# Routed rows in units of 128 instead of 256: 108 blocks for 120, with the passes and two shared blocks re-placed

## The chip, the cores and the metric

The kernel runs on one core of one Trainium2 chip. The metric is the device time of one execution in microseconds (us). An execution profiled by the hardware gives the trace.

## The reference

The input x has shape (32, 256, 128): 32 sequences of 256 tokens with 128 features, 8,192 tokens in all. The layer is a sandwich of a feed-forward part, attention, and the same feed-forward part again:

```python
x = x + 0.5 * ffn(layernorm(x), ...)
x = x + attn(layernorm(x), Wq, Wk, Wv, Wo)
x = x + 0.5 * ffn(layernorm(x), ...)
```

The feed-forward part is a mixture of 8 experts (128 to 512 to 128, with biases and GELU) of which each token takes the best two by a linear gate, weighted by a softmax over the two, plus a shared expert that every token takes:

```python
logits = xf @ gate_w + gate_b
top_w, top_i = jax.lax.top_k(logits, 2)
gw = jax.nn.softmax(top_w, axis=-1)
for e in range(8):
    h = gelu(xf @ w1[e] + b1[e])
    out = out + combine[:, e:e + 1] * (h @ w2[e] + b2[e])
shared = gelu(xf @ ws1 + bs1) @ ws2 + bs2
```

The attention forms a 128x128 matrix per sequence (a product of the token features with themselves, masked to 16 heads of 8, with a softmax) and applies it to the features, so it is a few small matrix products per sequence.

## The kernel before

**Blocks.** All expert work is cut into blocks of 512 rows. `up` (lines 650 to 662) multiplies the transposed rows in `xT` with w1 (as a bf16 high and low part: three matmuls per piece), ScalarE does the GELU (`gelus`, line 790), VectorE computes the low part of the result (`split_block`, line 1113, called gl below), and `down` (lines 664 to 685) multiplies with w2 (48 matmuls of 128 columns). A shared block ("S") belongs to one expert. A routed block ("R") consists of two units of 256 rows, and each unit belongs to one expert, which is read at run time: `look_up` reads the expert from `etab` and the row address from `rtab` into registers of SyncE, TensorE and ScalarE.

**Routing.** A chunk is 1,024 tokens. For each chunk GpSimd scatters the rows to their experts' stretches of a buffer in HBM (`scatter`, 16 indirect DMAs; "f" in `SENDS`), and after the expert work gathers the results of each token (`gather`, 16 indirect DMAs; "g"). Six groups of chunks are routed, and since counts are known only at run time, each group has a fixed number of blocks, enough for the worst case: 12 for two chunks, 20 for four, 88 in all, and 32 shared blocks beside them. When the last chunk of a group has its ranks, `table(j)` (lines 986 to 1041) on VectorE computes from the counts which expert and rows each unit has, and how gather addresses shift. SyncE then writes zero rows behind each expert's rows (`pad_slots`, line 404), waits for the scatters (`sent`) and issues one transposing DMA per unit.

**Order.** `ORDER` lists the blocks: shared of layer L=0, R0, R1, R2, shared of L=1 and half of L=2, R3, R4, R5, rest of the shared. Everything else is hung onto this sequence by hand. A step n runs `up(n+2)`, `parts(2n)`, `down(n+1)`, `parts(2n+1)` on TensorE, and correspondingly on the others: on VectorE `add_shared(n)` (where n is shared), `parts(2n)`, `split_block(n+2)`, `parts(2n+1)`; SyncE loads block n+5 in step n. So time is counted in half-steps h, and step n holds h=2n and h=2n+1. `START[L][s]` gives the half-step at which the pass of stage L over chunk s starts, and the plans give the offsets of its pieces. Stages 0 and 1 route for the first feed-forward part. Stages 2 and 3 (`MIDDLE`) combine the first part's results, do the attention and route for the second part: combine at +0 and +1, `stats0` +2, `norm0` +3, `gram` +5, `ga` +6 and so on to `slots`, `count` and, if the chunk closes a group, `table` at +20. Stages 4 and 5 combine the last results (+0, +1), and `STORE_AT` says when the chunk is stored. Scatters and gathers run on GpSimd in the order of `SENDS`: scatter (3,3), then the eight gathers of stages 4 and 5 stand at its end. A gather for pass k waits until pass k-2 is combined, because `yg` has two buffers.

Of the kernel before, what the change touches and what calls it, by code (L numbers as in the profile page):

```python
# [14 lines left out]
P = 128  # L15
# [10 lines left out]
BT = 4  # L26
BLOCK = BT * P
UT = 2
UNIT = UT * P
UNITS = BT // UT  # L30
# [12 lines left out]
ORDER = (("S", 0, 0, 8), ("R", 0), ("R", 1), ("R", 2), ("S", 1, 0, 8), ("S", 2, 0, 4), ("R", 3), ("R", 4),  # L43
# [3 lines left out]
START = ((-12, -8, -4, 0), (10, 18, 26, 34), (49, 63, 75, 87), (112, 124, 136, 148), (186, 193, 201, 209), (217, 224, 231, 238))  # L47
# [16 lines left out]
STORE_AT = ((196, 203, 222, 226), (230, 234, 240, 246))  # L64
# [8 lines left out]
def macaron_block(nc, x, wq, wk, wv, wo, gate_w, gate_b, w1, b1, w2, b2, ws1, bs1, ws2, bs2, out):  # L73
# [11 lines left out]

    group_tokens = [count * CHUNK for _, _, count in GROUPS]
# [3 lines left out]
    SPARE = [b * UNITS - r for b, r in zip(NB, RT)]  # L90
    base, first_unit, rows = [], [], 0
    for j in range(len(GROUPS)):
        base.append(rows)
        first_unit.append(sum(NB[:j]) * UNITS)
        rows += experts * CAP[j] + UNIT
    SHARED_ROWS = rows
    XROWS = SHARED_ROWS + 4 * PER_GROUP * CHUNK
    NU = sum(NB) * UNITS
    RTM = max(RT)
# [11 lines left out]
    with ExitStack() as ctx:  # L111
# [40 lines left out]
        tri = sb("tri", [1, experts, experts])  # L152
        nidx = sb("nidx", [1, RTM])
        zero = sb("zero", [P, UT, 2 * P], BF16)
# [33 lines left out]
        posge = sb("posge", [P, PER_GROUP * K2, experts])  # L188
        shift = sb("shift", [P, PER_GROUP * K2])
        hop = sb("hop", [P, experts])  # L190
# [24 lines left out]
        nb_i = sb("nb_i", [P, experts], I32)  # L215
        nb = sb("nb", [P, experts])
        cumm = sb("cumm", [1, experts, experts])
        cum = sb("cum", [1, experts])
# [80 lines left out]
        def routed(n):  # L299
            return BLOCKS[n][0] == "R"  # L300
# [10 lines left out]
        def unit_of(n, h):  # L311
            return first_unit[BLOCKS[n][1]] + BLOCKS[n][2] * UNITS + h

        def landed(n):
            return sum(16 * (UNITS if routed(m) else 1) for m in range(n % RING, n + 1, RING))
# [41 lines left out]
        def _(sp):  # L357
# [18 lines left out]
            def load_block(n):  # L376
# [9 lines left out]
                else:  # L386
# [53 lines left out]
            def parts(h):  # L440
                for L, s, at in due(h):
                    if "share" in at:
                        store_shared(L, s)
                        shared_out.add((L, s))
                        if (L, s) == (0, 0):
# [33 lines left out]
        def _(pool):  # L479
# [24 lines left out]
            put(pool.memset(etab[:, :], SH))  # L504
# [52 lines left out]
        def _(pe):  # L557
# [186 lines left out]
        def _(act):  # L744
# [46 lines left out]
            def gelus(n):  # L791
                es = [look_up(act, etab, unit_of(n, h), SH) for h in range(UNITS)] if routed(n) else [SH]
# [64 lines left out]
        def _(dve):  # L857
# [128 lines left out]
            def table(j):  # L986
# [3 lines left out]
                rt = RT[j]  # L990
                start = ecap[CAP[j]]
                rows = slice(first_unit[j] + SPARE[j], first_unit[j] + SPARE[j] + rt)
                if j == 0:
# [9 lines left out]
                step(dve.tensor_scalar(nb_i[:, :], cnt_i[:, :], UNIT.bit_length() - 1, None, ALU.arith_shift_right))  # L1003
                settle()
                step(dve.tensor_copy(nb[:, :], nb_i[:, :]))
                settle()
                step(dve.tensor_tensor(cumm[:, :, :], tri[:, :, :], bc(nb[0:1, :], experts), ALU.mult))
                settle()
                step(dve.reduce_sum(cum[:, :], cumm[:, :, :], AX.X))
                settle()  # L1010

                step(dve.tensor_tensor(le[:, 0:rt, :], bc(cum[:, :], rt), nidx[:, 0:rt].unsqueeze(2).to_broadcast([1, rt, experts]),
                                       ALU.is_le))
                settle()
                step(dve.reduce_sum(en[:, 0:rt], le[:, 0:rt, :], AX.X))
                step(dve.tensor_tensor(le2[:, 0:rt, :], le[:, 0:rt, :], bc(nb[0:1, :], rt), ALU.mult))
                settle()
                step(dve.reduce_sum(cp[:, 0:rt], le2[:, 0:rt, :], AX.X))
                step(dve.tensor_scalar(ok[:, 0:rt], en[:, 0:rt], float(experts), float(UNIT), ALU.is_lt, ALU.mult))
                settle()  # L1020
                step(dve.tensor_tensor(bi[:, 0:rt], nidx[:, 0:rt], cp[:, 0:rt], ALU.subtract))
                settle()
                step(dve.tensor_tensor(bo[:, 0:rt], bi[:, 0:rt], ok[:, 0:rt], ALU.mult))
                step(dve.tensor_scalar(ro[:, 0:rt], en[:, 0:rt], float(CAP[j]), float(base[j]), ALU.mult, ALU.add))
                step(dve.tensor_copy(etab[:, rows], en[:, 0:rt]))
                settle()
                step(dve.tensor_tensor(rtab[:, rows], ro[:, 0:rt], bo[:, 0:rt], ALU.add))

                step(dve.memset(hop[:, 0:1], float(SPARE[j] * UNIT)))
# [159 lines left out]
```

## Time and profile before

| | us |
|---|---|
| median of 3 runs | 896.84 |
| lowest, highest | 894.21, 900.23 |
| the profiled execution | 896.83 |
| its span, first to last instruction | 895.1 |
| mean granted TensorE clock in the span | 0.969 of full speed |

The span is what the trace covers; 1.7 us of the profiled execution's time lie outside it. In the trace, PE is TensorE's matmuls, PEld its weight loads, DVE VectorE, ACT ScalarE, POOL GpSimd and SP SyncE. A "q" behind an engine marks what its sequencer does itself, such as reading a register. Matmuls are pipelined, so the pace of starts says more than the duration of one.

### The profile page before, as it was taken

How to read it: one execution, taken by the hardware profiler on the slowest of the kernel's cores; microseconds unless marked ns; L12 is line 12 of the kernel's file. 1: busy time of each engine (PE TensorE's matmuls, PEld its weight loads, DVE VectorE, ACT ScalarE, POOL GpSimd, SP SyncE). 2: the span in 40 equal slices, each digit the busy share in tenths (PEclk: the TensorE clock that was granted, in tenths of full speed). 3: DMA queues.
4: the chain of work that ended last, by engine and by line, in shares of the span. 5: the costliest groups of instructions: out<-in, count | busy, mean ns of one | idle time of the engine just before them, and what ended most of it. 6: DMA issues, size and time to landing. Idle time of an engine off the chain costs nothing.

```text
span 895.1 us, 29025 instructions
## 1 busy us (share of the span) xinstructions
PE 810.6 (91%) x9547; PEld 716.5 (80%) x9578; DVE 686.2 (77%) x2142; ACT 546.6 (61%) x1256; POOL 540.4 (60%) x543
## 2 busy tenths in 40 slices
PE   2558899999999899999998999988999999999995
PEld 2346589999999898989766789888898898998774
DVE  6875987877876978788689799887876656666885
ACT  3545568668665867666644577755767665666441
POOL 3577715557774767342677753763070777777775
PEclk9968999999999999999999999999999999999998
DMA  7945425567756644535353435553445667895542
GB/s 222 287 125 133 127 59 131 134 159 172 160 132 149 137 116 93 142 79 119 101 123 110 115 77 125 117 125 92 91 129 134 139 154 153 182 180 145 139 121 86
DMA packets 232793, 118.89 MB, mean 133 GB/s; under 512 B 141583, under 2 KB 223310, under 8 KB 232654
## 3 DMA queue, kind: packets, MB, share of 16 engines
q1 hardware_dynamic: 216270, 83.44, 39.3%
q0 software_dynamic: 16384, 33.59, 15.7%
q8 instruction: 88, 1.44, 0.7%
q14 instruction: 51, 0.42, 0.2%
HBM read 25.99 MB, written 59.51 MB: 96 GB/s over the span
## 4 chain that ended last, share of the span: by engine, by line
PE 64%; DVE 14%; ACT 8%; issue 6%; POOL 5%; DMA 2%; SPq 1%; ACTq 0%; POOLq 0%; DVEq 0%
PE yps L682 9%; PE yps L683 8%; PE yps L684 8%; PE hps L660 8%; PE hps L661 8%; PE hps L659 8%; ACT xn L764 3%; PE c L627 3%; PE c L594 3%; POOL yg L544 3%; DVE gl L1113 3%; ACT g L800 3%; PE yps L674 2%; POOL slots_in L530 2%; PE c L621 2%
## 5 line engine op out<-in xcount | busy, mean ns | idle before, releaser
L800 ACT ACTIVATE g<-hps,b1t 128x256 f32<-128x256 f32 (+1 forms) x832 | 350.3, 520 | 118.6 <-PE hps L661 116.5
L530 POOL DMA_INDIRECT slots_in<-xhl,idx x256 | 265.9, 1039 | 255.0 <-DVE idx L974 144.0
L1113 DVE TENSOR_TENSOR gl<-g 128x512 bf16<-128x512 f32 x480 | 315.5, 692 | 110.4 <-ACT g L800 98.0
L682 PE MATMUL yps<-w2h,g 128*128 (+1 forms) x1920 | 333.1, 221 | 2.4 <-DVE gl L1113 2.3
L684 PE MATMUL yps<-w2h,gl 128*128 (+1 forms) x1920 | 332.6, 221 | 0.0
L683 PE MATMUL yps<-w2l,g 128*128 (+1 forms) x1920 | 332.6, 221 | 0.0
L544 POOL DMA_INDIRECT yg<-slots_out,gix x256 | 265.7, 1038 | 90.6 <-issue 77.4
L660 PE MATMUL hps<-xT,w1h 128*128 128x256 bf16 (+1 forms) x832 | 245.3, 295 | 2.2 <-issue 0.5
L661 PE MATMUL hps<-xT,w1l 128*128 128x256 bf16 (+1 forms) x832 | 245.3, 295 | 0.0
L659 PE MATMUL hps<-xT,w1h 128*128 128x256 bf16 (+1 forms) x801 | 233.0, 291 | 3.8 <-issue 1.9
L682 PEld LDWEIGHTS yps<-w2h,g 128*128 128x128 bf16 x1920 | 189.6, 99 | 8.2 <-DVE gl L1113 3.8
L683 PEld LDWEIGHTS yps<-w2l,g 128*128 128x128 bf16 x1920 | 189.7, 99 | 4.9 <-issue 0.5
L684 PEld LDWEIGHTS yps<-w2h,gl 128*128 128x128 bf16 x1920 | 189.4, 99 | 0.0
L809 ACT ACTIVATE yout<-yps 128x512 f32<-128x512 f32 x88 | 52.6, 597 | 137.3 <-PE yps L684 132.8
L659 PEld LDWEIGHTS hps<-xT,w1h 128*128 (+1 forms) x832 | 83.1, 100 | 28.3 <-issue 8.8
L661 PEld LDWEIGHTS hps<-xT,w1l 128*128 (+1 forms) x832 | 82.6, 99 | 25.8 <-issue 3.6
L660 PEld LDWEIGHTS hps<-xT,w1h 128*128 (+1 forms) x832 | 82.4, 99 | 20.8 <-issue 3.0
L764 ACT ACTIVATE xn<-X,nmr,rstd 128x128 f32<-128x128 f32 x192 | 76.5, 486 | 34.4 <-DVE nmr L913 32.7
L1053 DVE SCALAR_TENSOR_TENSOR X<-yg,wts,X 128x128 f32<-128x128 f32 x256 | 70.0, 346 | 3.5 <-DMA yg<-slots_out,gix 1.9
L587 PE MATMUL c<-idf,xn 128*128 128x128 f32 x192 | 29.6, 295 | 30.7 <-ACT xn L764 29.9
L587 PEld LDWEIGHTS c<-idf,xn 128*128 128x128 f32 x192 | 23.0, 151 | 33.4 <-ACT xn L764 17.1
L594 PEld LDWEIGHTS c<-gw,xnT 128*128 128x128 f32 x256 | 36.1, 225 | 15.2 <-ACT xnT L776 13.8
(140 smaller groups left out, 679.3 us busy)
## 6 DMA issues: line engine op xcount, KB each, us to landing
slots_out<-yout SPq DMA_DIRECT2D x88, 256.0 KB
slots_in<-xhl SPq DMA_DIRECT2D x16, 512.0 KB
slots_in<-zero SPq DMA_DIRECT2D x54, 128.0 KB
X<-in_L_attn_x_dram SPq DMA_DIRECT2D x8, 512.0 KB, 4.9
wst<-in_L_ffn_w_dram SPq DMA_DIRECT2D x16, 256.0 KB, 4.6
slots_in<-xhl,idx POOLq DMA_INDIRECT x256
yg<-slots_out,gix POOLq DMA_INDIRECT x256
out_dram<-X SPq DMA_DIRECT2D x32, 128.0 KB
```

The source lines that it names most:

```text
L530: pool.indirect_dma_start(xbuf[:, :], bass.IndirectOffsetOnAxis(idx[:, f % 2, a:a + 1], 0), xhl[:, f % 2, a % TILES, :], None).then_inc(sc ...
L544: pool.indirect_dma_start(yg[:, k % 2, a, :], None, ybuf[j][:, :], bass.IndirectOffsetOnAxis(gix[:, c, a:a + 1], 0))\
L659: pe.matmul(bank[:, own], at_expert(w1h, e, cols), xT[:, slot, 0, own], start=True, stop=False)
L660: pe.matmul(bank[:, own], at_expert(w1h, e, cols), xT[:, slot, 1, own], start=False, stop=False)
L661: last = pe.matmul(bank[:, own], at_expert(w1l, e, cols), xT[:, slot, 0, own], start=False, stop=True)
L682: pe.matmul(bank[:, t, :], gh, at_expert(w2h, e, cols), start=False, stop=False)
L683: pe.matmul(bank[:, t, :], gh, at_expert(w2l, e, cols), start=False, stop=False)
L684: last = pe.matmul(bank[:, t, :], gl[:, g, j, t * P:(t + 1) * P], at_expert(w2h, e, cols), start=False, stop=j == HC - 1 and t == BT - 1)
L764: last = act.activation(xn[:, g, t, :], X[:, c * TILES + t, :], ACT.Identity, bias=nmr[:, g, t:t + 1], scale=rstd[:, g, t:t + 1])
L800: last = act.activation(g32[:, n % 2, j, own], hps[j][:, own], ACT.Gelu, bias=b1t[:, bass.ds(e * HC + j, 1)])
L1053: step(dve.scalar_tensor_tensor(xc, yg[:, k % 2, ch * TILES + t, :], wts[:, ch, bass.ds(c * TILES + t, 1)], xc, ALU.mult, ALU.add))
L1113: dve.tensor_tensor(gl[:, g, j, :], g32[:, g, j, :], top_half(g32[:, g, j, :]), ALU.subtract).then_inc(lo_done, 1)
```

## The change

The unit becomes 128 rows, so an expert's share is rounded up to 128 rows instead of 256 and the worst case needs fewer blocks: 10 for a group of two chunks and 18 for one of four, 76 routed and 108 in all. Each expert's rows are taken in pairs (256 rows, one entry, one transposing DMA) as before, and an odd last unit of 128 is an entry of its own. The pairs fill the blocks from the front; the last two blocks of each group have four entries each ("mixed" blocks), which hold either pairs split in two or the odd units, filled from the end. `entries(n)` gives a block's table entries: two, or four for a mixed one. `up`, `down` and `gelus` are unchanged in text, but in a mixed block they run over four experts with 128 rows each. `table` computes pairs and odd units separately, merges them with a minimum, and corrects gather addresses at 16 bounds instead of 8. Zero rows behind an expert are 128 instead of 256. Blocks (1,0) and (1,1) of the shared ones move between R1 and R2. Starts of stages 2 to 5 and the stores come earlier.

```diff
-UT = 2
-UNIT = UT * P
-UNITS = BT // UT
+UNIT = P
+PAIR = 2 * UNIT
+PAIRS = BLOCK // PAIR
+UNITS = BLOCK // UNIT
-ORDER = (("S", 0, 0, 8), ("R", 0), ("R", 1), ("R", 2), ("S", 1, 0, 8), ("S", 2, 0, 4), ("R", 3), ("R", 4),
+ORDER = (("S", 0, 0, 8), ("R", 0), ("R", 1), ("S", 1, 0, 2), ("R", 2), ("S", 1, 2, 8), ("S", 2, 0, 4), ("R", 3), ("R", 4),
          ("R", 5), ("S", 2, 4, 8), ("S", 3, 0, 8))
-START = ((-12, -8, -4, 0), (10, 18, 26, 34), (49, 63, 75, 87), (112, 124, 136, 148), (186, 193, 201, 209), (217, 224, 231, 238))
+START = ((-12, -8, -4, 0), (10, 18, 26, 34), (46, 60, 72, 84), (106, 118, 130, 142), (172, 177, 182, 190), (195, 200, 204, 210))
-STORE_AT = ((196, 203, 222, 226), (230, 234, 240, 246))
+STORE_AT = ((180, 186, 202, 204), (206, 210, 214, 220))
...
+    ODD_BLOCKS = experts // UNITS
+    NP = [b * PAIRS for b in NB]
+    LONE = ODD_BLOCKS * UNITS
+    ALONE = [(b - ODD_BLOCKS) * PAIRS for b in NB]
...
-        def unit_of(n, h):
-            return first_unit[BLOCKS[n][1]] + BLOCKS[n][2] * UNITS + h
+        def entries(n):
+
+            _, j, i = BLOCKS[n]
+            pure = NB[j] - ODD_BLOCKS
+            if i < pure:
+                return [first_entry[j] + i * PAIRS + h for h in range(PAIRS)]
+            return [first_entry[j] + ALONE[j] + (i - pure) * UNITS + h for h in range(UNITS)]
...
-                    for h in range(UNITS):
-                        row = look_up(sp, rtab, unit_of(n, h), XROWS - UNIT)
-                        sp.dma_start_transpose(xT[:, slot, :, h * UNIT:(h + 1) * UNIT], xbuf[bass.ds(row, UNIT), :])\
+                    own = entries(n)
+                    span = BLOCK // len(own)
+                    for h, at in enumerate(own):
+                        row = look_up(sp, rtab, at, XROWS - PAIR)
+                        sp.dma_start_transpose(xT[:, slot, :, h * span:(h + 1) * span], xbuf[bass.ds(row, span), :])\
                             .then_inc(block_in[slot], 16)
...
-                return [look_up(pe, etab, unit_of(n, h), SH) for h in range(UNITS)]
+                return [look_up(pe, etab, at, SH) for at in entries(n)]
...
+                step(dve.tensor_tensor(by_two(etab[:, mixed]), twice(en[:, alone:np_]), by_two(en[:, np_:rt]), ALU.min))
...
-                step(dve.tensor_tensor(posge[:, 0:n, :], allpos.unsqueeze(2).to_broadcast([P, n, experts]), bc(start[:, :], n), ALU.is_ge))
-                settle()
-                step(dve.tensor_tensor(posge[:, 0:n, :], posge[:, 0:n, :], bc(hop[:, :], n), ALU.mult))
+                step(dve.tensor_tensor(posge[:, 0:n, :], allpos.unsqueeze(2).to_broadcast([P, n, 2 * experts]), all_of(bounds[:, :, :]),
+                                       ALU.is_ge))
+                settle()
+                step(dve.tensor_tensor(posge[:, 0:n, :], posge[:, 0:n, :], all_of(hop[:, :, :]), ALU.mult))
```

Counted from the diff, `table` has 24 computing instructions before (memsets aside) and 42 after.

## Rows read from the trace of the kernel before

**Rows 1.** The page: busy time, share of the span and instructions of each engine.

```profile
PE 810.6 (91%) x9547; PEld 716.5 (80%) x9578; DVE 686.2 (77%) x2142; ACT 546.6 (61%) x1256; POOL 540.4 (60%) x543
```

**Rows 2.** Timeline of GpSimd: start us, us, engine line op (first, last of 144).

```profile
692.23 0.96 POOL L530 DMA_INDIRECT slots_in<-xhl,idx  x1 [21.50 <-DVE idx L974]
...
886.67 0.94 POOL L544 DMA_INDIRECT yg<-slots_out,gix  x1 [0.30 <-issue]
```

**Rows 3.** Lines 544 and 1113, 692 to 888 us: duration ns min/median/max, first and last start.

```profile
L544 POOL DMA_INDIRECT yg<-slots_out,gix x128: 940/947/3417, 713.5 to 886.7; - x128
...
L1113 DVE TENSOR_TENSOR gl<-g x136: 677/692/749, 698.0 to 879.2; 128x512 bf16<-128x512 f32 x136
```

**Rows 4.** The chain that ended last, its final pieces: start us, us, what.

```profile
886.67 2.48 DMA yg<-slots_out,gix
889.17 2.19 DVE X L1053 x8
```

**Rows 5.** Line 674, once per shared block, 823 to 879 us.

```profile
L674 PE MATMUL yps<-b2rep,sel x11: 381/381/381, 823.4 to 878.3; 96*128 96x512 bf16 x11
```

**Rows 6.** Timeline of TensorE: `ga` of stage 2 (four) and stage 3 (first three).

```profile
262.14 0.33 PE L627 MATMUL c<-wkT,gram 128*128 128x128 f32 x1
314.90 0.44 PE L627 MATMUL c<-wkT,gram 128*128 128x128 f32 x2
362.89 0.44 PE L627 MATMUL c<-wkT,gram 128*128 128x128 f32 x2
411.29 0.44 PE L627 MATMUL c<-wkT,gram 128*128 128x128 f32 x2
495.91 0.38 PE L627 MATMUL c<-wkT,gram 128*128 128x128 f32 x2
541.37 0.50 PE L627 MATMUL c<-wkT,gram 128*128 128x128 f32 x3
587.44 0.39 PE L627 MATMUL c<-wkT,gram 128*128 128x128 f32 x2
```

**Rows 7.** Timeline of VectorE: first and last of the third `table`, then gl.

```profile
225.81 0.17 DVE L996 COPY cnt<-c 128x8 f32<-128x8 f32 x1 [0.76 <-PE c L613]
...
232.23 0.23 DVE L1040 TENSOR_TENSOR gix<-pos,shift 128x64 int32<-128x64 f32 x1
232.37 0.69 DVE L1113 TENSOR_TENSOR gl<-g 128x512 bf16<-128x512 f32 x1
```

**Rows 8.** VectorE's groups by form: busy us, mean ns.

```profile
L917 DVE TENSOR_TENSOR xhl<-xn,xhl 128x1024 bf16<-128x1024 f32 x16 | 19.5, 1222 | 6.1 <-ACT xhl L772 6.1
L1035 DVE TENSOR_TENSOR posge<-posge,hop 128x256 f32<-128x256 f32 x4 | 1.7, 426 | 0.1
L1035 DVE TENSOR_TENSOR posge<-posge,hop 128x512 f32<-128x512 f32 x2 | 1.4, 692 | 0.1
```

**Rows 9.** Timeline of VectorE from the first combine of stage 3.

```profile
475.69 2.19 DVE L1053 SCALAR_TENSOR_TENSOR X<-yg,wts,X 128x128 f32<-128x128 f32 x8
477.80 2.49 DVE L1113 TENSOR_TENSOR gl<-g 128x512 bf16<-128x512 f32 x4
...
487.96 0.17 DVE L913 SCALAR_TENSOR_TENSOR nmr<-mv,rstd 128x8 f32<-128x8 f32 x1
```

**Rows 10.** Timeline of VectorE: `idx` of chunk (2,3) and of chunk (3,1).

```profile
461.00 0.18 DVE L974 TENSOR_SCALAR idx<-pos 128x16 int32<-128x16 f32 x1
...
593.03 0.17 DVE L974 TENSOR_SCALAR idx<-pos 128x16 int32<-128x16 f32 x1
```

**Rows 11.** Timeline of TensorE: it waits behind the fifth `table`.

```profile
607.69 0.58 PE L627 MATMUL c<-watt,prob 128*128 128x128 f32 x1 [5.49 <-DVE prob L1097]
```

**Rows 12.** Windows: length, busy us of PE, PEld, DVE, ACT, POOL, granted clock, DMA.

```profile
362.90:411.30 48.40, 46.43 (x553) 43.19 (x550) 39.94 (x138) 33.08 (x81) 16.75 (x16) 0.96 0.43 102
541.40:587.40 46.00, 44.40 (x551) 42.16 (x550) 40.23 (x141) 33.52 (x84) 30.28 (x30) 1.00 0.56 124
```

**Rows 13.** TensorE's sequencer in one routed block, 236.85 to 242.5 us.

```profile
L659 PEldq FUSED_REGOPS  x8: 46/46/46, 237.0 to 238.6; - x8
L682 PEldq ALU_OP  x8: 32/32/32, 239.3 to 241.3; - x8
L334 PEldq TENSOR_LOAD <-etab x2: 295/364/432, 241.6 to 242.1; - x2
```

**Rows 14.** Timeline of the weight loads of one `down`: two, 26 loads apart.

```profile
240.42 0.10 PEld L683 LDWEIGHTS yps<-w2l,g 128*128 128x128 bf16 x1
...
241.87 0.10 PEld L682 LDWEIGHTS yps<-w2h,g 128*128 128x128 bf16 x1
```

**Rows 15.** Scatter (2,3) as a group of line 530, 465 to 488.3 us.

```profile
L530 POOL DMA_INDIRECT slots_in<-xhl,idx x16 | 18.5, 1157 | 4.9 <-issue 4.9
```

**Rows 16.** Timeline of SyncE where R2 opens: zero rows, then transposes.

```profile
258.80 6.29 SPq L408 DMA_DIRECT2D slots_in<-zero  x8
267.81 7.05 SPq L394 DMA_TRANSPOSE xT<-slots_in  x4
```

More of the change, by code:

```diff
@@ L187, in macaron_block @@
         pos = sb("pos", [P, PER_GROUP, K2])
-        posge = sb("posge", [P, PER_GROUP * K2, experts])
+        posge = sb("posge", [P, PER_GROUP * K2, 2 * experts])
         shift = sb("shift", [P, PER_GROUP * K2])
-        hop = sb("hop", [P, experts])
+        hop = sb("hop", [P, experts, 2])
+        bounds = sb("bounds", [P, experts, 2])
         gix = sb("gix", [P, chunks, K2], I32)
@@ L214, in macaron_block @@
         cnt_i = sb("cnt_i", [P, experts], I32)
[L215 to L218, printed above, removed]
+        nb_i = sb("nb_i", [P, 2, experts], I32)
+        nb = sb("nb", [P, 2, experts])
+        cumm = sb("cumm", [P, 2, experts, experts])
+        more = sb("more", [1, experts])
+        odds = sb("odds", [P, experts])
+        span = sb("span", [P, experts])
+        rowe = sb("rowe", [1, RTM])
+        rowh = sb("rowh", [1, LONE // 2, 2])
+        cum = sb("cum", [P, 2, experts])
         le = sb("le", [1, RTM, experts])
@@ L309, in opens_group @@
             return n < TOTAL and routed(n) and BLOCKS[n][2] == 0
-        def unit_of(n, h):
-            return first_unit[BLOCKS[n][1]] + BLOCKS[n][2] * UNITS + h
+        def entries(n):
[4 more added lines that the diff above has]
+            return [first_entry[j] + ALONE[j] + (i - pure) * UNITS + h for h in range(UNITS)]
         def landed(n):
-            return sum(16 * (UNITS if routed(m) else 1) for m in range(n % RING, n + 1, RING))
+            return sum(16 * (len(entries(m)) if routed(m) else 1) for m in range(n % RING, n + 1, RING))
         def stores_until(r, slot):
@@ L791, in gelus @@
             def gelus(n):
-                es = [look_up(act, etab, unit_of(n, h), SH) for h in range(UNITS)] if routed(n) else [SH]
+                es = [look_up(act, etab, at, SH) for at in entries(n)] if routed(n) else [SH]
                 span = BLOCK // len(es)
@@ L1025, in table @@
-                step(dve.tensor_copy(etab[:, rows], en[:, 0:rt]))
                 settle()
-                step(dve.tensor_tensor(rtab[:, rows], ro[:, 0:rt], bo[:, 0:rt], ALU.add))
-                step(dve.memset(hop[:, 0:1], float(SPARE[j] * UNIT)))
-                step(dve.tensor_scalar(hop[:, 1:experts], nb[:, 0:experts - 1], float(UNIT), -float(CAP[j]), ALU.mult, ALU.add))
+                step(dve.tensor_tensor(rowe[:, 0:rt], ro[:, 0:rt], bo[:, 0:rt], ALU.add))
+                settle()
@@ new lines, in table, with twice, by_two @@
+                alone = ALONE[j]
+                at = first_entry[j]
+                mixed = slice(at + alone, at + alone + LONE)
+                def twice(values):
+                    return values.unsqueeze(2).to_broadcast([1, LONE // 2, 2])
+                def by_two(values):
+                    return values.rearrange("a (q h) -> a q h", h=2)
+                step(dve.tensor_copy(etab[:, at:at + alone], en[:, 0:alone]))
+                step(dve.tensor_copy(rtab[:, at:at + alone], rowe[:, 0:alone]))
@@ new lines, in table @@
+                step(dve.tensor_tensor(by_two(etab[:, mixed]), twice(en[:, alone:np_]), by_two(en[:, np_:rt]), ALU.min))
+                step(dve.tensor_tensor(rowh[:, :, :], twice(rowe[:, alone:np_]), second[:, :, :], ALU.add))
+                settle()
+                step(dve.tensor_tensor(by_two(rtab[:, mixed]), rowh[:, :, :], by_two(rowe[:, np_:rt]), ALU.min))
+                step(dve.tensor_copy(bounds[:, :, 0], start[:, :]))
+                step(dve.scalar_tensor_tensor(bounds[:, :, 1], pairs, float(PAIR), start[:, :], ALU.mult, ALU.add))
```

78 lines of the change are left out of this document (50 added, 28 removed).

## The prediction

> **What bounds the kernel now.** I read the page's busy shares first. TensorE's matmuls are busy for 91% of the span [rows 1], which suggests that twelve blocks less mean twelve blocks' time less. A shared block costs 54.9 us / 10 = 5.49 us where nothing else runs [rows 5], so that would be 66 us. The chain that ended last says otherwise: it ends in the last gather's landing and the last combine [rows 4], not in a matmul. The timeline of GpSimd shows why. From 692.23 us on it issues 144 indirect DMAs (scatter (3,3), then the eight gathers of stages 4 and 5) without a pause until 887.6 [rows 2]. A median one is 0.947 us and 0.30 us of issue lie before each, so 144 take 180 us at the least; they took 195.4 [rows 2, 3]. Nothing in this run of sends waits for a block. So the kernel has two parts: up to 692.2 TensorE and VectorE share the path in lockstep, and from there GpSimd alone sets the end: 692.2 + 195.4 + 7.5 (landing, last combine, last store) = 895.1.
>
> Scatter (3,3) can't start before its `idx`, which stands at START[3][3] + 20: half-step 168 before, 162 after. The chip sees only three blocks less up to there, whatever the total. That is the frame of my sum. Of the 12 blocks, nine disappear where TensorE has time to spare.
>
> **The change, part by part.** (a) Six half-steps less before scatter (3,3), 2.75 us each [rows 5]: -16.5 us. Three are dropped before stage 2, three before stage 3.
>
> (b) The table grows by 18 instructions. Small ones follow one another in 0.08 to 0.2 us; taking 0.15, that is 2.7 us. In a group of four chunks the three `posge` instructions go from 512 to 1,024 elements, 0.69 to 1.22 us by the nearest row: 1.6 us; with longer sums, 4.6 us in all. In a group of two, 256 to 512 (0.43 to 0.69): 3.8 us in all [rows 8]. The third table took from 225.81 to 232.4 [rows 7] and would end at 237.0. Behind it on VectorE stand, now two half-steps later, gl (2.5), and then pass (2,0), which started five half-steps later before: combine, gl, combine, `stats0`. From the first combine to the end of the norm's factors took 12.4 us [rows 9]; less one 0.7 us `add_shared`, which this place lacks, 11.7. Then 3.4 us of `norm0` and 4.4 us of `gram` and `up` lie before `ga`. (487.96 to 495.91 in [rows 6, 9] is 8.0.) So `ga` starts at 237.0 + 2.5 + 11.7 + 7.8 = 259.0, against 262.1 before [rows 6]. The dropped half-steps promised 8.2 us and give 3.1: +5.1. Gather (2,0) is landed by about 242, before its second combine at 244, so it is not what waits.
>
> (c) Stage 2 moves from odd to even starts. In stage 3, which had even ones, `ga` to `ga` takes 45.5 and 46.1 us; in stage 2, 48.0 and 48.4 for the same 12 half-steps, and 52.8 for 14, which would be 51 at stage 3's pace [rows 6]. Part of this is the clock: 0.96 of full speed in the one window, 1.00 in the other [rows 12]. I take the whole: -6. Ends: 0 and -6.
>
> (d) The fourth table (chunk (2,3)) stood five half-steps before pass (3,0), now two. Before, `idx` to `ga` took 461.0 to 495.9, 34.9 us [rows 6, 10]. After, VectorE has one after another: 2.2 us to the count, 6.6 + 4.6 of table, 2.5 of gl, 0.7 of `add_shared`, 12.4 to the factors [rows 9], then 7.9: 36.9. So instead of -8.2 this place gives +2.0: +10.2.
>
> (e) The fifth table (chunk (3,1)) stands as before in front of pass (3,2)'s softmax, and TensorE waited 5.5 us behind it [rows 11]. Its 3.8 us more come on top: +3.8.
>
> (f) Mixed blocks. The matmuls cost nothing: 24 of 256 columns become 48 of 128, and 128-column ones with their own load run at 1.45 / 26 = 0.056 us each [rows 14], so 2.7 us against 2.6. But TensorE's sequencer computes a weight address per expert and piece: eight groups in `up` take 0.23 us each, eight in `down` 0.2 to 0.3, two reads of `etab` 0.84 [rows 13]. This all fits in 5.5 us, barely. A mixed block doubles it: 1.8 + 1.7 + 0.3 + 0.85 more, less 0.5 of slack: about 4.2 us over, at 9.7 us. Eight mixed blocks lie before scatter (3,3): 33.6 us at full price, the upper end. Most is covered by other matmuls of the passes: a step there averages 46 / 6 = 7.7 us [rows 6], and only the middle step of a pair of mixed blocks carries both doubled halves. I take 2 us per pair at R2 and R3, 2.5 at R0, 0.5 at R1, which falls into the wait of (b): +7. Lower end 0.
>
> By the Trainium skill, "TensorE: Matmul & The Clock Gate", section "Back-to-back issue gap", 128-column matmuls with their loads sustain about 81 ns each; the rows show 56. By the page eight mixed `up`s would cost 8 x 48 x 0.025 = 10 us more, and the result would be about 908.
>
> (g) In the last part, the excess of 195.4 over 180 us goes with the blocks beside it: 136 gl, 34 blocks [rows 3], 0.45 us each. After there are 26: -3.6. (h) Two `add_shared` now come behind the last combine: +1.4.
>
> SyncE's queue: zero rows are half as long but as many; 176 register reads and transposes stay 176, four in a mixed block, of half size, where two transposes took 3.5 us [rows 16] in a block of 5.5. They stay hidden. ScalarE's GELUs in 128 columns: about 1 us more per mixed block on an engine at 61% [rows 1]: hidden; without cover it would be 8.
>
> **Sum.** -16.5 + 5.1 - 6 + 10.2 + 3.8 + 7 = +3.6 at scatter (3,3); -3.6 + 1.4 behind it: +1.4. Span 895.1 + 1.4 = 896.5, and with the 1.7 us outside it 898.2, from a profiled execution of 896.83 that is the median of the runs (896.84).
>
> **The rivals.** *Faster: VectorE swallows the tables.* It is busy for 77% [rows 1], so the squeezes (b) and (e) may vanish: 8.9 us. At (d) something else would then wait: scatter (2,3) takes 18.5 + 4.9 = 23.4 us [rows 15], and two transposes and landing some 7 more [rows 16], so R3's first `up` starts no earlier than `idx` + 31; only about 2 us of (d) come back. That gives 898.2 - 11 = 887, and 880 if the mixed blocks are covered as well. Against it: [rows 11] show TensorE waiting behind a table already. Chance 0.22.
>
> *Slower: the sequencer's work on mixed blocks is not covered.* At the full 4.2 us it gives 898.2 - 7 + 33.6 = 925; from 1.8 us per block (14.6 for the eight, 7.6 over what I took) it ends above 905.8. For it: a normal block's sequencer work already fills 5.5 us [rows 13]. Against it: pass steps are longer. Chance 0.25.
>
> *The whole 66 us.* It would need the last 144 sends to stop being the bound. They can't start before the `idx` of half-step 162 and take at least 180 us. TensorE, from the same moment, waits some 25 us until R5's first rows are there (scatter (3,3), then transposes), then has 22 blocks of 5.5 us and two mixed ones' excess, 129 us: about 155 in all. It is done some 37 us before GpSimd, so nothing it saves there shows. Chance below 0.02. The same sum says that the blocks don't overtake the sends as the new bound.
>
> **How the numbers follow.** The likeliest case, chance 0.52, is 898.2, with a range of its own of 889 to 906. The 8-in-10 range takes in both rivals' nearer parts: 882 to 913. A measurement of this kernel can tell about 1% from no change, 888 to 906: faster 0.22, same 0.53, slower 0.25.
>
> **What would show it.** Right: 144 sends without a pause to the end, in about 192 us, starting at 690 to 700; TensorE done before them, waiting for VectorE at the combines in the last 100 us; tables of 9 to 11 us; `idx` (2,3) to `ga` (3,0) about 37 us; `ga` to `ga` in stage 2 about 46 us; steps with mixed blocks of 9 to 10 us outside passes (R4, R5). Wrong: pauses in the sends for `combined` or a store; a start of scatter (3,3) before 685 (VectorE had slack) or after 705 (the sequencer).

## The result, and the profile after

The changed kernel takes 910.59 us (median of 4 runs) against 895.92 us, a ratio of 1.0152 (95% interval 1.0123 to 1.0181): slower by 1.5%. 545 fewer recorded matmuls (9,002 for 9,547) and 34 us less of busy TensorE brought no time back.

| | before | after |
|---|---|---|
| profiled execution, us | 896.83 | 910.63 |
| span, us | 895.1 | 908.9 |
| `idx` of chunk (3,3) | 691.3 | 704.0 |
| the 144 sends behind it | 195.4 | 194.7 |
| last send's end to the end of the span | 7.5 | 9.2 |

The page of the changed kernel, busy time by engine (as [rows 1]):

```profile
PE 777.0 (85%) x9002; PEld 676.7 (74%) x9002; DVE 671.5 (74%) x2202; ACT 516.8 (57%) x1244; POOL 542.4 (60%) x538
```

TensorE's idle time rose by more than its busy time fell. The timeline of GpSimd, first and last of the 144 sends, and the last pieces on the other engines (as [rows 2, 4]):

```profile
704.98 0.96 POOL L553 DMA_INDIRECT slots_in<-xhl,idx  x1 [21.23 <-DVE idx L997]
...
898.70 0.94 POOL L567 DMA_INDIRECT yg<-slots_out,gix  x1 [0.30 <-issue]
901.22 2.19 DVE L1114 SCALAR_TENSOR_TENSOR X<-yg,wts,X 128x128 f32<-128x128 f32 x8 [7.39 <-DMA yg<-slots_out,gix]
903.98 1.29 DVE L1129 SCALAR_TENSOR_TENSOR X<-yps,X 128x512 f32<-128x512 f32 x2 [0.57 <-DVE X L1114]
905.30 1.79 SPq L443 DMA_DIRECT2D out_dram<-X  x4
```

The sends run without a pause again and set the end again. VectorE waits longer for them (7.39 us before the last combine, 1.86 in the kernel before), and the two `add_shared` (1.29 us) stand behind it. The difference of 13.8 us in the span is therefore almost all (12.7) in the 704.0 for 691.3. The timeline of TensorE gives `ga` of stages 2 and 3 (as [rows 6]):

```profile
266.57 0.50 PE L650 MATMUL c<-wkT,gram 128*128 128x128 f32 x3
320.04 0.50 PE L650 MATMUL c<-wkT,gram 128*128 128x128 f32 x3
365.69 0.50 PE L650 MATMUL c<-wkT,gram 128*128 128x128 f32 x3
415.22 0.55 PE L650 MATMUL c<-wkT,gram 128*128 128x128 f32 x3
499.35 0.50 PE L650 MATMUL c<-wkT,gram 128*128 128x128 f32 x3
544.95 0.61 PE L650 MATMUL c<-wkT,gram 128*128 128x128 f32 x4
590.93 0.50 PE L650 MATMUL c<-wkT,gram 128*128 128x128 f32 x3
655.08 0.50 PE L650 MATMUL c<-wkT,gram 128*128 128x128 f32 x3
```

Most intervals are within 1 us of before or shorter (45.7 for 48.0). Two stand out: 49.5 us to the fourth, where R2's mixed blocks lie, and 64.2 us to the eighth for 54.4, where the fifth table and R3's mixed blocks lie. TensorE's wait in this last interval, from its timeline (as [rows 11]), and the third table on VectorE (as [rows 7]):

```profile
614.70 2.08 PE L650 MATMUL c<-watt,prob 128*128 128x128 f32 x8 [9.00 <-DVE prob L1158]
```

```profile
230.00 0.17 DVE L1018 COPY cnt<-c 128x8 f32<-128x8 f32 x1 [0.71 <-PE c L636]
...
241.24 0.23 DVE L1101 TENSOR_TENSOR gix<-pos,shift 128x64 int32<-128x64 f32 x1
```

The wait is 9.0 us for 5.5 and the table 11.5 us for 6.6, within 0.3 us of what the prediction had. The windows of the intervals between `ga` 2, 3, 4 and between 7, 8 (columns as [rows 12]):

```profile
320.00:365.70 45.70, 44.28 (x543) 42.11 (x542) 36.86 (x124) 32.99 (x82) 33.07 (x32) 1.00 0.53 123
365.70:415.20 49.50, 47.37 (x599) 44.88 (x598) 41.14 (x144) 34.31 (x93) 16.52 (x16) 0.97 0.40 103
590.90:655.10 64.20, 51.69 (x603) 47.33 (x602) 49.12 (x188) 35.03 (x97) 18.66 (x18) 0.89 0.35 91
```

With mixed blocks TensorE is busier (47 to 52 us for 44), and from within the 9 us wait on part of the interval ran at the lower of the clock's two levels (1.2 of 2.4 GHz): 0.89 granted, 0.97 before.

A mixed pair is best seen in R5, where no pass runs beside it. TensorE's timeline of line 697, which opens each `down`, and its sequencer's address work in the `up` between (line 682, as [rows 13]):

```profile
778.12 0.38 PE L697 MATMUL yps<-b2rep,sel 96*128 96x256 bf16 x2
...
785.97 0.41 PE L697 MATMUL yps<-b2rep,sel 96*128 96x256 bf16 x2
...
793.84 0.60 PE L697 MATMUL yps<-b2rep,sel 96*128 96x128 bf16 x4
...
803.51 0.39 PE L697 MATMUL yps<-b2rep,sel 96*128 96x128 bf16 x4
```

```profile
L682 PEldq FUSED_REGOPS  x16: 46/46/46, 789.7 to 793.4; - x16
```

Steps of 7.9, 7.9 and 9.7 us where a block has 5.5, so 8.9 us more for the pair, and sixteen address groups at 0.25 us each: the sequencer takes 3.9 us for an `up` that the array could do in 2.7. The 9.7 also has a wait of 2.1 us for gl in it, and a granted clock of 0.82.

### The profile page after: what moved, and what is told of

It reads as the page before. It is cut to its first block, busy times and chain, and to the rows that moved or that the text cites. A ratio compares the mean times of both kernels' runs of the same rounds, so it can differ in the third digit from the quotient of the medians.

```text
span 908.9 us, 27875 instructions
## 1 busy us (share of the span) xinstructions
PE 777.0 (85%) x9002; PEld 676.7 (74%) x9002; DVE 671.5 (74%) x2202; ACT 516.8 (57%) x1244; POOL 542.4 (60%) x538
## 4 chain that ended last, share of the span: by engine, by line
PE 51%; POOL 14%; DVE 13%; issue 10%; ACT 6%; SPq 2%; DMA 2%; ACTq 0%; POOLq 0%; DVEq 0%
POOL yg L567 11%; PE hps L682 7%; PE yps L706 6%; PE yps L705 6%; PE yps L707 6%; PE hps L683 6%; PE hps L684 6%; PE c L650 3%; PE c L617 3%; ACT xn L787 3%; POOL slots_in L553 3%; DVE gl L1174 2%; PE c L610 2%; ACT g L823 2%; SPq L417 2%
## 5 line engine op out<-in xcount | busy, mean ns | idle before, releaser
L823 ACT ACTIVATE g<-hps,b1t 128x256 f32<-128x256 f32 (+2 forms) x832 | 328.4, 502 | 154.1 <-PE hps L684 152.5
L1174 DVE TENSOR_TENSOR gl<-g 128x512 bf16<-128x512 f32 x432 | 282.3, 690 | 91.6 <-ACT g L823 86.9
L705 PE MATMUL yps<-w2h,g 128*128 (+1 forms) x1728 | 313.7, 225 | 23.2 <-DVE gl L1174 23.1
L706 PE MATMUL yps<-w2l,g 128*128 (+1 forms) x1728 | 313.1, 225 | 0.1
L707 PE MATMUL yps<-w2h,gl 128*128 (+1 forms) x1728 | 313.0, 225 | 0.0
L682 PE MATMUL hps<-xT,w1h 128*128 128x256 bf16 (+2 forms) x832 | 236.2, 284 | 16.5 <-issue 11.3
L683 PE MATMUL hps<-xT,w1h 128*128 128x256 bf16 (+2 forms) x832 | 234.5, 282 | 0.0
L684 PE MATMUL hps<-xT,w1l 128*128 128x256 bf16 (+2 forms) x832 | 233.8, 281 | 0.0
L705 PEld LDWEIGHTS yps<-w2h,g 128*128 128x128 bf16 x1728 | 174.6, 101 | 30.2 <-DVE gl L1174 19.9
L706 PEld LDWEIGHTS yps<-w2l,g 128*128 128x128 bf16 x1728 | 174.8, 101 | 5.3 <-issue 0.4
L832 ACT ACTIVATE yout<-yps 128x512 f32<-128x512 f32 x76 | 45.6, 600 | 137.6 <-PE yps L707 123.1
L682 PEld LDWEIGHTS hps<-xT,w1h 128*128 (+1 forms) x832 | 82.8, 100 | 49.1 <-issue 23.0
L697 PE MATMUL yps<-b2rep,sel 96*128 96x256 bf16 (+2 forms) x208 | 43.1, 283 | 10.4 <-DVE X L1129 10.4
L610 PEld LDWEIGHTS c<-idf,xn 128*128 128x128 f32 x192 | 23.0, 151 | 33.2 <-ACT xn L787 17.0
```

The source lines that it names most:

```text
L610: last = pe.transpose(bank[:, t, :], xn[:, n % 2, h * HALF + t, :], idf[:, :])
L682: pe.matmul(bank[:, own], at_expert(w1h, e, cols), xT[:, slot, 0, own], start=True, stop=False)
L683: pe.matmul(bank[:, own], at_expert(w1h, e, cols), xT[:, slot, 1, own], start=False, stop=False)
L684: last = pe.matmul(bank[:, own], at_expert(w1l, e, cols), xT[:, slot, 0, own], start=False, stop=True)
L705: pe.matmul(bank[:, t, :], gh, at_expert(w2h, e, cols), start=False, stop=False)
L706: pe.matmul(bank[:, t, :], gh, at_expert(w2l, e, cols), start=False, stop=False)
```

## The experiments

The times at which the first blocks run vary between executions of identical code: `idx` (1,3) stood at 221.3 us in the kernel before, at 223.1 in e10 and at 217.2 in e12, which are the same up to there. Part of this is the clock. Each of the three passes from `idx` (1,0) to (1,3) takes either 25.8 to 26.2 us, at a granted clock of 1.00, or 27.4, at 0.94, in all three runs. So I count from `idx` (1,3) on. From there to `idx` (3,3): 469.9 us before, 478.9 after. In the table, i3 is `idx` (1,3), and g21 to g24, g31 to g34 are `ga` of chunks (2,0) to (3,3):

| | i3-g21 | g21-g24 | g24-idx(2,3) | idx(2,3)-g31 | g31-g33 | g33-g34 | g34-idx(3,3) | sum |
|---|---|---|---|---|---|---|---|---|
| before | 40.8 | 149.2 | 49.7 | 34.9 | 91.5 | 54.4 | 49.4 | 469.9 |
| after | 41.5 | 148.6 | 49.0 | 35.1 | 91.6 | 64.2 | 48.9 | 478.9 |
| e1 | 37.1 | 145.0 | 48.4 | 35.1 | 91.5 | 57.7 | 49.1 | 463.8 |
| e2 | 37.6 | 145.0 | 48.4 | 35.9 | 91.4 | 63.3 | 49.0 | 470.6 |
| e5 | 41.4 | 148.2 | 49.0 | 35.1 | 91.5 | 62.0 | 49.2 | 476.4 |
| e4 | 40.3 | 148.2 | 49.1 | 35.2 | 91.5 | 60.4 | 49.1 | 473.7 |
| e6 | 45.3 | 150.4 | 49.7 | 39.2 | 91.6 | 60.7 | 49.3 | 486.3 |
| e11 | 38.2 | 152.4 | 49.0 | 33.2 | 96.4 | 60.4 | 48.8 | 478.4 |

**e1: the mixed blocks' price.** On TensorE and ScalarE:

```diff
-                return [look_up(pe, etab, at, SH) for at in entries(n)]
+                return [look_up(pe, etab, at, SH) for at in entries(n)[::len(entries(n)) // 2]]
...
-                es = [look_up(act, etab, at, SH) for at in entries(n)] if routed(n) else [SH]
+                es = [look_up(act, etab, at, SH) for at in entries(n)[::len(entries(n)) // 2]] if routed(n) else [SH]
```

> The changed kernel, but TensorE and ScalarE treat a mixed block as two pairs: they read two entries of etab instead of four and work in 256 columns. The rows are loaded as before, in four pieces. (The second and fourth unit get the wrong expert where they differ, so this leaves the choice of two units in a mixed block out.) Theory S (the mixed blocks cost time because TensorE's sequencer computes twice as many addresses): the eight mixed blocks before scatter (3,3) lose their excess, read from the changed kernel's steps as about 4.8 us at R0, 4.1 at R2, 5.6 at R3 and about 1 at R1; idx of (3,3) moves from 704.0 to about 689, the time from 910.6 to about 895. Rival V (VectorE's tables set the loss, mixed blocks only share the place): idx (3,3) stays above 700, the time falls by under 4 us.

Measured: 891.97 us, ratio to before 0.9960 (0.9927 to 0.9993), 18.6 us less than the changed kernel; 15.1 us of it between `idx` (1,3) and `idx` (3,3): 4.4 at R1, 4.3 at R2, 6.4 at R3. So without the mixed blocks' form the change would have been level or slightly faster, and V as the rival falls. R0's mixed pair lies between `idx` (1,1) and (1,2), in these windows (the changed kernel, then e1):

```profile
167.60:199.30 31.70, 28.88 (x379) 25.21 (x378) 20.76 (x69) 21.43 (x64) 16.53 (x16) 1.00 0.62 151
171.00:198.40 27.40, 27.06 (x332) 25.36 (x330) 20.68 (x68) 19.34 (x49) 16.46 (x16) 0.94 0.68 156
```

That is 4.3 us, though e1 ran there at the lower granted clock. So all four pairs cost something, 19.4 us by this count.

**e2: TensorE's half alone, with its matmuls left in 128 columns.**

```diff
-                return [look_up(pe, etab, at, SH) for at in entries(n)]
+                own = entries(n)
+                found = [look_up(pe, etab, at, SH) for at in own[::len(own) // 2]]
+                return [e for e in found for _ in range(len(own) // 2)]
```

> The changed kernel, but TensorE reads only two entries of etab for a mixed block and uses each expert twice: still 48 matmuls of 128 columns in up, but half the reads and half the addresses. ScalarE keeps four entries. (Two of the four units get the wrong expert on TensorE.) Theory S: as e1_mixed_as_pairs, within 2 us, about 896, since matmul form and ScalarE's sixteen GELUs are free. Rival M (the 128-column matmuls with their own weight loads are what costs, or ScalarE): the time stays within 3 us of the changed kernel's 910.6.

Measured: 900.23 us (1.0028 to 1.0086 of before), 10.4 less than the changed kernel. At R1 and R2 the gain of e1 is there within 0.5 us (37.6 and 145.0): the 128-column form is free there, the reads and addresses are what costs. An `up` of a mixed block takes 2.6 us there for the changed kernel's 3.7 to 4.3. At R3 almost nothing is gained (63.3 for 64.2), which no theory had. Much of this is the clock. The windows from the end of TensorE's 9 us wait to g34, for the changed kernel, e1 and e2:

```profile
614.70:655.10 40.40, 37.26 (x419) 33.94 (x420) 29.13 (x108) 24.79 (x70) 3.36 (x3) 0.90 0.35 87
606.60:640.60 34.00, 32.40 (x368) 30.80 (x369) 27.38 (x101) 22.67 (x55) 4.53 (x3) 0.94 0.36 95
604.20:643.70 39.50, 36.26 (x418) 35.23 (x419) 29.03 (x108) 24.89 (x70) 4.53 (x3) 0.84 0.33 88
```

e2 had the lowest granted clock of the three, 0.84, and its second mixed `up` took 4.6 us there (629.9 to 634.5 us, granted 0.54) where its other ones at a granted clock of 1.00 took 2.6 to 2.7. Time multiplied by granted clock gives an estimate of what a window would take at full clock; it fits the passes of 27.4 us at 0.94 and 25.8 at 1.00. It gives 36.4, 32.0 and 33.2 us: of the mixed form's 4.4 us at full clock, TensorE's half takes 3.2. Whether the clock fell by chance or because ScalarE still had its four entries, no run shows.

**e5: ScalarE's half alone** (the second hunk of e1 only).

> The changed kernel, but only ScalarE treats a mixed block as two pairs: two reads of etab and eight GELUs of 256 columns instead of four and sixteen of 128. TensorE keeps its four entries. (Two of the four units get the wrong bias where experts differ, so their choice on ScalarE is left out.) Runs so far: with both engines at two entries the time fell 18.6 us, with TensorE alone 10.4. Theory A (ScalarE's part is a cost of its own, at R3's pair inside the passes): idx (3,3), counted from idx (1,0), comes 4 to 7 us earlier than in the changed kernel, nearly all of it between ga (3,2) and ga (3,3); the time is about 905. Rival (the two costs overlap: ScalarE's only shows once TensorE's is gone, since TensorE is late anyway): within 2 us of 910.6.

Measured: 908.93 us, 1.7 less than the changed kernel, and the runs overlap; in the trace i3 to `idx` (3,3) takes 2.5 us less, 2.2 of it at R3. As measured, TensorE's half alone gives 0.9 us at R3, ScalarE's alone 2.2, and both together, with the 256-column form, 6.4. That looks like two engines that cover each other, but e5's window behind the wait (38.2 us) had a granted clock of 0.94, and by the same estimate is 35.9 us at full clock for the changed kernel's 36.4: ScalarE's half alone is worth some 0.5 us, and most of the 2.2 is clock. At R1 and R2 it is TensorE alone.

**e3: what binds the last part.** The last twelve shared blocks are left out of the changed kernel:

```diff
-          ("R", 5), ("S", 2, 4, 8), ("S", 3, 0, 8))
+          ("R", 5))
```

> The changed kernel without its last twelve shared blocks (those behind R5), so their contribution to the output is left out; stores don't wait for them. Theory P (from scatter (3,3) on GpSimd's 144 sends alone set the end): sends start at the same time, need 190 to 194.6 us, and the end moves only by the missing adds behind the last combine: 903 to 909 us. Rival T (TensorE's blocks still bind the last part): 12 x 5.5 = 66 us less, about 845.

Measured: 898.13 us. Its timeline of GpSimd has the first and last of the 144 sends, and that of TensorE its last matmul:

```profile
701.81 0.96 POOL L554 DMA_INDIRECT slots_in<-xhl,idx  x1 [21.91 <-DVE idx L998]
...
887.92 0.94 POOL L568 DMA_INDIRECT yg<-slots_out,gix  x1 [0.30 <-issue]
```

```profile
801.96 0.22 PE L708 MATMUL yps<-w2h,gl 128*128 x1
```

TensorE is idle for the last 94 us and the time moves by 12 us, not 66: theory P holds and T falls. But it moved more than P said: the sends took 187.1 us for 194.7, which is 0.63 us less per block left out, they started 3.2 us sooner, and the end behind them is 1.7 us shorter without the adds.

**e4: table half a step later.**

```diff
-              rank=19, take_ranks=20, slots=20, weights=20, count=20, table=20, share=17)
+              rank=19, take_ranks=20, slots=20, weights=20, count=20, table=21, share=17)
```

> The changed kernel, table of stages 2 and 3 one half-step later (+21 for +20), so on VectorE it stands behind the gl of its step and not in front of it. Theory V: gl of that block goes ahead of the 9 to 11 us of table, TensorE's wait in front of the softmax at chunk (3,1) (step of 17.0 us, 8.85 idle) shrinks by 2 to 4 us, the one at chunk (2,3) by 2 to 3; idx (3,3) comes about 5 us earlier, the time about 905. Rival S (tables don't cost, mixed blocks do), or the wait only moves to the next gl: within 1.5 us of the changed kernel.

Measured: 907.56 us, 3.0 less, with runs that overlap (903.86 to 909.91 against 906.61 to 910.85); `idx` (3,3) comes 5.2 us earlier, counted from `idx` (1,3), of which 3.8 at the fifth table, 1.2 at the third, nothing at the fourth. The trace bears out theory V at two of the three places.

**e6: the tables' price in the kernel before.** Scratch work in every table:

```diff
+                settle()
+                for k in range(18):
+                    step(dve.tensor_tensor(spare[:, k % 2, :], start[:, :], nb[:, :], ALU.add))
+                    if k % 2:
+                        settle()
+                for k in range(3):
+                    step(dve.tensor_tensor(wide[:, 0:n, :], posge[:, 0:n, 0:6], posge[:, 0:n, 0:6], ALU.add))
+                    settle()
```

> The kernel before with every table made longer by 18 small and three wide VectorE instructions that write to scratch tiles nobody reads, about 4 to 5 us each. Theory V (the longer tables cost by themselves): in the old places only the one at chunk (3,1) stands in TensorE's way, 4 to 5 us; the others have five half-steps before the next pass: idx (3,3) 4 to 7 us later, the time about 901. Rival F (VectorE swallows them everywhere, 77% busy): within 1.5 us of before's 896. Rival B (each of the three tables between chunk (1,3) and chunk (3,1) is paid in full): 13 us, 909.

Measured: 913.90 us (1.0167 to 1.0212 of before). Tables grew by 3.8 to 4.5 us; the path grew by 4.5 at the third, 4.3 at the fourth and 6.3 at the fifth. Rival B holds: they are paid in full and more, also where five half-steps lie between them and the next pass. The wait behind the fifth, from the waits of 594 to 656 us:

```profile
PE c L629 <- DVE prob L1107: 9.3, 1, 9.3
```

**e7: a shared block between the two mixed ones.**

```diff
-ORDER = (("S", 0, 0, 8), ("R", 0), ("R", 1), ("S", 1, 0, 2), ("R", 2), ("S", 1, 2, 8), ("S", 2, 0, 4), ("R", 3), ("R", 4),
-          ("R", 5), ("S", 2, 4, 8), ("S", 3, 0, 8))
+ORDER = (("S", 0, 0, 8), ("R", 0, 0, 9), ("S", 1, 0, 1), ("R", 0, 9, 10), ("R", 1, 0, 9), ("S", 1, 1, 2), ("R", 1, 9, 10),
+         ("R", 2, 0, 17), ("S", 1, 2, 3), ("R", 2, 17, 18), ("S", 1, 3, 8), ("S", 2, 0, 4),
...
```

> The changed kernel with one shared block placed between the two mixed blocks of each group, taken from the next shared ones; the block count, the passes' half-steps and the table stay, nothing is left out. A shared block needs no address work. Theory S: the sequencers' double work of one mixed block is then spread over a block that has none, and most of the excess before scatter (3,3) goes, 8 to 14 us: time about 899, range 896 to 903. Rival (each mixed block costs by itself wherever it stands, for example since each doubled half is longer than its step): within 3 us of 910.6.

Measured: 912.24 us. From `idx` (1,3) to `idx` (3,3) it takes 476.9 us, 2.0 less (3.3 less at R1, 2.2 at R3, but 2.3 more around R2 and 1.1 more behind R3), and its sends take 199.6 us for 194.7. The rival holds: a mixed block costs beside a shared block too. The longer sends are a matter of a few: six of the 144 take 2.9 to 3.4 us, in the changed kernel four take 2.9 to 3.2, in the kernel before one takes 3.4 and one 1.8. The first of the changed kernel's four, from GpSimd's timeline, and what VectorE's has then:

```profile
782.17 2.89 POOL L567 DMA_INDIRECT yg<-slots_out,gix  x1 [0.30 <-issue]
781.76 2.49 DVE L1174 TENSOR_TENSOR gl<-g 128x512 bf16<-128x512 f32 x4
```

Each of these twelve sends begins 0.41 to 0.42 us behind the start of a VectorE instruction that others follow without a gap (four gl among them in all but the 1.8), and in the changed kernel each ends 0.8 us behind the last of the four gl. Many other sends begin within such runs at another offset and take 0.94 to 1.5 us. So a shift of some tenths of a microsecond between the two engines seems to decide; that VectorE's run is the cause is inferred, since no run moved it alone.

**e8: e7 with table at +21.**

> e7_mixed_apart with table one half-step later as in e4_tables_at_21. If the two costs are of different places they add: e7's time less 3 to 5 us, about 895, level with the kernel before. If the table's place only mattered because TensorE's sequencer was late as well, it is e7's time within 1 us.

Measured: 911.15 us. That is 1.1 less than e7, and the runs overlap. The fifth table's interval falls to 59.6, but `idx` (2,3) to g31 rises to 36.8. They don't add.

**e9: three half-steps given back.**

```diff
-... (106, 118, 130, 142), ...
+... (109, 121, 133, 145), ...
```

> The changed kernel with stage 3 three half-steps later: starts 109, 121, 133, 145 for 106, 118, 130, 142. This undoes the second of the two squeezes and puts stage 3 on odd starts. From the traces so far the three half-steps saved 4.2 us of 8.2 there (idx (2,3) to ga (3,0): 39.2 with long tables in the old places, 35.0 in the new). Theory V: idx (2,3) to ga (3,0) is about 39, so +4. Theory C (odd starts cost 2 us per pass, through the order on VectorE and TensorE's clock): ga to ga in stage 3 about 48 for 45.7 and 45.9. Both: about +8, 919. If neither (the three half-steps are worth nothing and parity nothing): 911.

Measured: 922.02 us. `idx` (2,3) to g31 takes 41.5 us, 6.5 more; the next two passes 46.6 and 48.3 for 45.6 and 46.0, the first at a granted clock of 1.00, the second at 0.96; the one behind the fifth table 58.8 for 64.2, and g34 to `idx` (3,3) 53.0 for 48.9. So the squeezed half-steps were worth having, and odd starts cost on the passes without a table: 1.0 us at full clock, 2.3 with the lower one. Counted from `idx` (1,3) it is 8.5 us, the time rose by 11.4.

**e11: table cut in two.** Everything from `bounds` on becomes a function of its own:

```diff
+AIM_AT = (-3, 5, 54, 114, 148, 166)
...
+                settle()
+                dve.sem_inc(table_ready, 1)
+
+            def aim(j):
...
+                for j, at_h in enumerate(AIM_AT):
+                    if at_h == h:
+                        aim(j)
```

> The changed kernel with table cut in two: what the loads need (etab, rtab, zero rows) stays at +20; what only the gathers need (bounds, hop, the three wide instructions, gix) runs later, at half-steps 54, 114, 148 and 166 for groups 2 to 5, in steps where TensorE had no idle time, and gathers wait for it by a semaphore of its own. All work is done. Theory V (each table between chunk (1,3) and chunk (3,1) is paid in full where it stands): 5 to 6 us less at group 2, 5 to 6 at group 3, 4 to 5 at group 4, if the second halves are free where they now stand: idx (3,3) 14 us earlier, time about 897, range 894 to 902. Rival (VectorE's total work on the path counts, wherever it stands): within 3 us of 910.6.

Measured: 910.59 us, the changed kernel's time. Each place of a table gives something, though less than theory V had (3.3 us at the third, 1.9 at the fourth, 3.7 at the fifth, 8.9 together), and the second halves are paid where they now stand: g21 to g24 rises by 3.8 us, g31 to g33 by 4.8. The rival holds.

**e10: the kernel before on even starts.**

```diff
-... (49, 63, 75, 87), ...
+... (48, 62, 74, 86), ...
```

> The kernel before with stage 2 one half-step earlier and so on even starts: 48, 62, 74, 86 for 49, 63, 75, 87. Nothing else. Theory C (even starts make a pass 2 us shorter): ga to ga in stage 2 about 51, 46, 46 for 52.8, 48.0, 48.4; idx (3,3) about 5 us earlier, the time about 891. Rival (the shorter interval in the changed kernel comes from its other blocks): intervals unchanged within 1 us, time 896 within 2.

Measured: 891.23 us, ratio 0.9938 (0.9912 to 0.9964). Its `ga` of stage 2:

```profile
260.33 0.50 PE L627 MATMUL c<-wkT,gram 128*128 128x128 f32 x3
313.61 0.50 PE L627 MATMUL c<-wkT,gram 128*128 128x128 f32 x3
359.18 0.50 PE L627 MATMUL c<-wkT,gram 128*128 128x128 f32 x3
405.10 0.50 PE L627 MATMUL c<-wkT,gram 128*128 128x128 f32 x3
```

45.6 and 45.9 us for 48.0 and 48.4, at a granted clock of 1.00 for 0.96, but 53.3 for the first interval, which was 52.8. Theory C holds for the passes of 12 half-steps.

**e12: e10 with table at +21**, all 120 blocks.

> The kernel before (120 blocks, units of 256) with the two moves that the runs so far showed to be worth something: stage 2 on even starts (48, 62, 74, 86) as in e10_before_even (-4.6 us) and table at +21 as in e4_tables_at_21, where ga (3,2) to ga (3,3) fell from 64.2 to 60.3. The interval is 54.5 in the kernel before and its table 3.5 us shorter. If the table's place pays here too, that interval falls to about 51 and the time is about 888, range 885 to 891. Rival (the wait only moves to the next gl, so what VectorE has to do on the stretch counts and not its order): within 1.5 us of e10_before_even's 891.2.

Measured: 886.52 us, ratio 0.9894 (0.9872 to 0.9916), 4.7 less than e10; by the ratios to the kernel before as timed beside each, 3.9 less. The window between its `ga` (3,2) and (3,3) is 51.3 us, 54.9 in e10:

```profile
576.00:627.30 51.30, 46.26 (x552) 43.78 (x551) 44.04 (x162) 32.92 (x82) 17.88 (x18) 0.97 0.39 98
```

With 5.5 us of table the later place pays here too: TensorE's 5.5 us wait in front of the softmax is gone, and a shorter one of 3.1 us for VectorE's counts stands in the same window. 1.6 us are lost again up to `idx` (3,3) (50.9 for 49.3). It beats both kernels, by 9.4 and 24 us.

## Why the prediction was right or wrong

The likeliest case, within 1% at 898.2, did not come; the result, 910.6, lies inside the 8-in-10 range of 882 to 913 at its upper end and is the third case, slower by over 1%, which had a chance of 0.25. Of the signs, scatter (3,3) was to start at 690 to 700 us; it started at 704.98, at the mark that was named for the sequencer.

**The frame was right.** The end is `idx` (3,3) plus 144 sends; twelve blocks fewer don't show in the last part (e3). The ends of the two parts were forecast at +3.6 and -2.2 and came at +12.7 and +1.1. Of the 12.7, 3.8 lie before `idx` (1,3), where the spread of the start and R0's pair come together, and the rest behind it.

**(f), the mixed blocks, was mis-sized.** The step "I take 2 us per pair at R2 and R3, 2.5 at R0, 0.5 at R1, which falls into the wait of (b)" gave 7. e1 measures 15.1 us at R1, R2 and R3 alone, for which I had taken 4.5, and 4.3 at R0 for 2.5: 19.4 for 7. The step that failed is the overlap. R1 was not covered by VectorE's wait: 4.4 us, nearly all TensorE's (e2). At R2 and R3 the other matmuls of the passes covered less than assumed: 4.3 and 6.4 us for 2 each, of the 6.4 some 2 us clock by the estimate under e2. ScalarE's four reads and sixteen GELUs, which I had called hidden, are so at R1 and R2; at R3 no more than 1.2 us are left for them and for the matmuls' form beyond TensorE's lookups. The price of 4.2 us per block as such was right: R5's pair took 8.9 us more over three steps for 8.4, some of it clock. The slower rival gave 905.8 as its crossing point at 1.8 us per block; 19.4 over the eight blocks is 2.4, and by the rival's own sum, 898.2 - 7 + 19.4, the time is 910.6. That it lands so exactly is luck: the terms that follow were off by -4.3, +1.6, +2.9 and +0.3, which nearly cancels.

**(a), (b), (d), (e): the net of each place holds, the mechanism only in part.** I had them at -16.5 + 5.1 + 10.2 + 3.8 = +2.6. e1 against before, which has these and (c) but no mixed blocks on the compute engines, gives -6.1 with (c) and so some -1.7 without its 4.4, 4.3 less than forecast. By place, forecast and e1: -3.1 and -3.7 at the third table, +2.0 and +0.2 at the fourth, +3.8 and +3.3 at the fifth. But I let the tables cost only by squeezing the passes behind them. e6 shows them paid in full (4.5, 4.3, 6.3) in their old, roomy places, and the half-steps in turn are worth more than I gave them: 45.3 - 37.1 = 8.2 us at the first three (e6 against e1), all of what they promised, and 4.1 (against e6) to 6.5 (against e9) at the second. In the 8.2 and the 6.5 odd starts also become even ones, so part of them is (c)'s: a single half-step, from 49 to 48 in e10, gave 3.6 us at the first place. The fourth and fifth table's own waits were near what was forecast (35.1 against 36.9; 9.0 against 5.5 + 3.8).

**(c), even starts: right, and somewhat less.** 4.4 us in e10 for the 6 taken: the two intervals of 12 half-steps gave 2.4 each, the one of 14 nothing. The 51 us forecast for that one take the two extra half-steps at a bare block's 5.5 us; with the 53.3 of e10 they took 7.7. Most of a 2.4 is the clock: 48.0 us at 0.96 would be 46.1 at full clock, for 45.6, and e9's odd pass at a full clock took 1.0 more than the even one. That the order on the engines gives the rest is only inferred.

**(g) did not come.** I had -3.6 for fewer blocks beside the sends and they gained 0.7. The term took the excess as an even 0.45 us per block. The trace shows it uneven: the changed kernel's four sends of 2.9 to 3.2 us (under e7) have 8.1 us more than four median ones, the kernel before has two with 3.3 us more, so without these 4.7 us the sends would have taken 5.4 us less, for the 3.6 forecast. Of e3's 7.6 us less, some 5 are such long sends too, so its 0.63 us is an average, not a price of a block. **(h)** was +1.7 for +1.4.

**The rivals.** That VectorE swallows the tables is refuted by e6 and e11. That all 66 us show is refuted by e3. By the Trainium skill, "TensorE: Matmul & The Clock Gate", section "Back-to-back issue gap", which has about 81 ns for a 128-column matmul in a stream with its weight load, the 128-column form should, as an estimate, have cost about 10 us more over the eight blocks, so 2.4 per pair. e2 keeps the form and comes within 0.5 us of e1 at R1 and R2, and its 48 matmuls take 2.6 us, 56 ns each at a granted clock of 1.00, so here the measurement decides against it.

## What to carry to other kernels

Work that is looked up at run time had a price per lookup here, on the sequencers, that didn't shrink with the piece: halving the piece doubled some 5 us of address work under 5.5 us of matmuls, and what the saved blocks gave was eaten by eight that ran longer. Before fewer blocks are worth anything, find out which part of the kernel they bind; here the last fifth is bound by the issue of indirect DMAs, and only three of twelve lay before it. On this stretch, where the engines work in lockstep, VectorE's added work was paid wherever it stood, so moving it away didn't help (e11), while its position against the step (first or second half) did: two such moves alone gave 1.1%. And before two stretches are compared, look at the granted clock of each: at R3 it hid most of what e2 took out.

## What the runs showed that was not expected

- A half-step's parity: a pass took 48.0 to 48.4 us from odd starts and 45.6 to 45.9 from even ones with the same work (e10), and 46.6 and 48.3 for 45.6 and 46.0 the other way round (e9). Where it was 48, the granted clock was 0.96; otherwise 1.00.
- VectorE is busy for 77% of the span, yet 3.8 to 4.5 us more in three tables cost 15 us (e6): its share says nothing of slack on this path.
- Identical code reached `idx` (1,3) at 217.2 to 223.1 us; part of it are passes of 27.4 us at a granted clock of 0.94 for 25.8 to 26.2 at 1.00.
- 144 sends took 187.1 to 199.6 us with no pause in them; the median one stayed at 0.94 to 0.96 us. A few of 2.9 to 3.4 us, each begun beside four gl in a row, make most of the difference.
